# Extra transposes of the identity on TensorE during its long waits in a fused two-layer decoder kernel

## The chip, the cores and the metric

One core of one Trainium2 chip. The metric is the device time of one launch in microseconds (us), the median over runs of the same kernel. Engines are named as the profile does: PE is TensorE (PEld its weight loads), DVE is VectorE, ACT is ScalarE, POOL is GpSimd, SP is SyncE, which only issues DMAs.

## What is computed

Eight sequences of 256 tokens with 256 features (f32) go through two post-norm decoder layers:

```python
x = ln(x + attn0(x))                 # 8 query heads of 128, one shared K and V
x = ln(x + xattn0(x, ctx, ctx))      # one head, masked by length, then W and b
x = ln(x + ffn0(x))                  # rmsnorm, 16-head attention, residual,
                                     # rmsnorm, 8 experts, top 2 of them
x = ln(x + scan(x) @ w_out.T + b)    # linear recurrence over the tokens
x = ln(x + xattn1(ctx, ctx, x))      # 16 heads
x = ln(x + ffn1(x))                  # one expert of 8 per sequence, by its mean
```

## The kernel before

All engines run one program each, written out by hand in the order of execution; semaphores order them against each other. An instruction of PE that waits holds back everything behind it on PE.

**First layer** (`first_phase` and `second_phase`, lines 1073 to 1241). Bodies b = 0 to 9 overlap three stages of three sequences: the eight heads of sequence b, the cross attention of b-1, and the end of b-2 (out-projection, routing). In body 8 there are no heads any more (only the cross attention and the 16-head attention of sequence 7 and the end of sequence 6), and in body 9 only the end of sequence 7. There PE waits often, above all for DVE. `first_phase` has steps i = 0 to 10. XATT (line 1127) is the product with the values of the cross attention, N2T (line 1130) the transposes of the second rmsnorm, LOGIT (line 1133) the gate, QM and KM (lines 1139 and 1141) the projections of the 16-head attention, `ranks` (line 1062) the position of each token within its expert. `second_phase` runs the four quads Q (four heads each): `score` (line 1010), the maxima over keys on DVE, `turn_max` (line 1035, transposes of the maxima), `scoreT` (line 1022, the scores again, transposed, with the maximum subtracted), the exponentials on ACT, `weighted` (line 1043) and `turn_back` (line 1054).

**Plan** (DVE, lines 1700 to 1738). After the last ranks DVE works out in a chain of 14 steps, each with an increment of the semaphore `plan`, which 39 slots of 128 rows belong to which expert. At step 11 SP may load the first slot. PE waits for `plan` at 11, for the expert weights, and then for the rows of slot 0 (`slot_x`, line 1244).

**Slots** (lines 1244 to 1296). Each of 39 slots: two transposes (line 1248), up-projections (`slot_up`), four transposes, down-projection (`slot_down`).

**Second layer** (lines 1327 to 1434). POOL gathers the expert rows of a sequence with four indirect DMAs (`gather`, line 681), DVE combines them (`comb`, up to line 1769) and norms them (`x3_ok`). Bodies b = -2 to 10, each of four windows. `window(Q, before, after)` (line 1327) issues `score` of quad Q, `weighted` of Q-2, `before()`, `scoreT` of Q-1, `turn_max` of Q, `turn_back` of Q-2 and `after()`. `a0` transposes x3 (X3T), `b1` (line 1386) is the product after the scan (SSM, it waits for `scan_ok`), `a3` (line 1408) projects half of the keys (K0H), transposes x4 (X4T, it waits for `x4_ok`) and projects half of the queries (Q0H).

**Banks.** [...] Each of the lists WA, FA, WC and FC hands out two of them by the parity of the index (TURN is even in WA and WC); `W.free(pe, c, i)` waits until the previous content of the bank of (c, i) has been copied out, `W.full` until PE has filled it, `W.out` until (c, i) itself has been copied out. Banks 0 to 3 (`hs_ps`, `sc_ps`, `pt_ps`) belong to the scores and are free in the plan.

Almost every matmul is recorded at line 966, the helper `mm`. An f32 matmul leaves two records in the profile, and its records and those of a transpose are both called MATMUL; those whose first operand is s_ident are the transposes (line 991 in `turn`, 1040 in `turn_max`, 1059 in `turn_back`, 1094 for the probabilities, 1248 and 1265 in the slots).

Of the kernel before, what the change touches and what calls it, by code (L numbers as in the profile page):

```python
# [12 lines left out]
P = 128  # L13
B = 8
# [27 lines left out]
def build(nc, A, out):  # L42
    with ExitStack() as ctx:
# [40 lines left out]
        ident = sb("ident", [P, P])  # L84
# [222 lines left out]
        plan = sem("plan")  # L307
# [14 lines left out]
        gi = sem("gi")  # L322
# [62 lines left out]
        def has(c):  # L385
            return 0 <= c < B

        def quad(Q):
            return 0 <= Q < QUADS
# [574 lines left out]
        def _(pe):  # L964
# [21 lines left out]
            def turn(W, b, i, src):  # L986

                W.free(pe, b, i)
                for t in range(T2):
                    for d in range(D2):  # L990
                        ins = pe.transpose(W.ps(i)[:, d, t * P:(t + 1) * P], src[:, t, d * P:(d + 1) * P], ident[:])  # L991
                W.fill(ins, i)
# [61 lines left out]
            def turn_back(H, Q):  # L1054
# [4 lines left out]
                    ins = pe.transpose(H.W.ps(BACK)[:, t, 0:P], H.OTq[:, Q % 2, t * P:(t + 1) * P], ident[:])  # L1059
                H.W.fill(ins, BACK)  # L1060

            def ranks(c):

                pe.wait_ge(cnt_ok, c + 1)
                FA.free(pe, c, RANK)
                rk = FA.ps(RANK)[:, 0, :]
                mm(rk[:, 0:E], upper[:], cnt[:, 0, :], 0, 1)
                mm(rk[:, E:2 * E], upper[:], cnt[:, 1, :], 0, 2)
                mm(rk[:, E:2 * E], ones[:], cnt[:, 0, :], 1, 2)
                mm(rk[:, 2 * E:3 * E], ones[:], cnt[:, 0, :], 0, 2)  # L1070
                FA.fill(mm(rk[:, 2 * E:3 * E], ones[:], cnt[:, 1, :], 1, 2), RANK)

            def first_phase(b):
                heads, cross, route = has(b), has(b - 1), has(b - 2)
                for i in range(H0 + 3):
                    if heads and i < H0:
                        if i == 0:
                            need(pe, m_exp, 2 * NQ * (b - 1))
                            FA.out(pe, b, P0)
                        if i % 2 == 0:  # L1080
                            FA.out(pe, b, (P1, P2, P3, P4)[i // 2])
                        if i >= 2:
                            pe.wait_ge(expd, H0 * b + i - 1)
                        for t in range(T2):
                            ins = mm(sc_ps[i % 2][:, t, :], QT[:, i, t * P:(t + 1) * P], KT[:], 0, 1)
                        ins.then_inc(scores, 1)
                    if heads and 2 <= i < H0 + 2:
                        k = i - 2
                        pe.wait_ge(normed, H0 * b + k + 1)
                        if k >= 2:  # L1090
                            pe.wait_ge(turned_sb, H0 * b + k - 1)
                        for t in range(T2):
                            for m in range(T2):
                                ins = pe.transpose(pt_ps[k % 2][:, m, t * P:(t + 1) * P],
                                                   probs[k % 3][:, t, m * P:(m + 1) * P], ident[:])
                        ins.then_inc(turned, 1)
                    if heads and i >= 3:
                        k = i - 3
                        pe.wait_ge(turned_sb, H0 * b + k + 1)
                        WA.free(pe, b, AV + k)  # L1100
                        for m in range(T2):
                            ins = mm(WA.ps(AV + k)[:, 0, :], V[:, m, :], probsT[k % 2][:, m, :], m, T2)
                        WA.fill(ins, AV + k)

                    if route and i == 0:
                        turn_back(HA, 4 * (b - 2) + 3)
                    if cross and i == 0:
                        FA.out(pe, b - 1, X1T)
                        FA.free(pe, b - 1, XSC)
                        for t in range(T2):  # L1110
                            for d in range(D2):
                                ins = mm(FA.ps(XSC)[:, t, :], tT[:, d, t * P:(t + 1) * P], cT[:, d, :], d, D2)
                        FA.fill(ins, XSC)
                    if route and i == 1:

                        WA.out(pe, 4 * (b - 2) + 3, BACK)
                        turn(FA, b - 2, OMT, On)
                    if route and i == 2:
                        FA.out(pe, b - 2, OMT)
                        lin(FA, b - 2, PROJ, nT, wom)  # L1120
                    if cross and i == 2:
                        pe.wait_ge(x_exp, b)
                        turn(FA, b - 1, XTU, r)
                    if cross and i == 3:
                        FA.out(pe, b - 1, XTU)
                        FA.out(pe, b - 1, CTXW)
                        lin(FA, b - 1, XATT, tT, cW)
                    if route and i == 5:
                        pe.wait_ge(n2_ok, b - 1)
                        turn(FA, b - 2, N2T, n2)  # L1130
                    if route and i == 6:
                        FA.out(pe, b - 2, N2T)
                        lin(FA, b - 2, LOGIT, nT, wg, E)
                    if cross and i == 7:
                        pe.wait_ge(n1_ok, b)
                        turn(FA, b - 1, N1T, r)
                    if cross and i == 8:
                        FA.out(pe, b - 1, N1T)
                        linT(FA, b - 1, QM, wqm, nT)
                    if cross and i == 9:  # L1140
                        linT(FA, b - 1, KM, wkm, nT)
                    if route and i == 9:
                        ranks(b - 2)
                    if cross and i == 10:
                        lin(WA, b - 1, VM, nT, wvm)
# [13 lines left out]
            def second_phase(b):  # L1159
# [17 lines left out]
                    score(HA, q, quiet)  # L1177
                if this:
                    outer(b, 0, 6)
                if heads:  # L1180
                    turn_max(HA, q)
                    score(HA, q + 1, maxed(q))
                if this:
                    outer(b, 6, 12)
                if heads:
                    scoreT(HA, q, maxed(q + 1))
                    turn_max(HA, q + 1)
# [89 lines left out]
            def expert_of(s):  # L1277
                return pe.value_load(slot_e[0:1, s:s + 1], min_val=0, max_val=E - 1)

            pe.wait_ge(plan, 11)  # L1280
            pe.wait_ge(wM_in, 48 * B)
            slot_x(0)
            now = expert_of(0)
            slot_up(0, now)
# [42 lines left out]
            def window(Q, before, after):  # L1327

                def tops(p):
                    if Q < QUADS:  # L1330
                        pe.wait_ge(m_max, 2 * (QUADS + Q) + (p + 1))

                def raised(p):
                    if Q >= 2:
                        pe.wait_ge(m_exp, 2 * (QUADS + Q - 2) + (p + 1))

                if quad(Q):
                    if Q % NQ == 0:
                        FC.out(pe, Q // NQ, K0H)
                        FC.out(pe, Q // NQ, Q0H)  # L1340
                    if Q % NQ == 2:
                        FC.out(pe, Q // NQ, K1H)
                        FC.out(pe, Q // NQ, Q1H)
                    score(HC, Q, raised)
                if quad(Q - 2):
                    if (Q - 2) % NQ == 0:
                        FC.out(pe, (Q - 2) // NQ, V1)
                    weighted(HC, Q - 2)
                before()
                if quad(Q - 1):  # L1350
                    scoreT(HC, Q - 1, tops)
                if quad(Q):
                    turn_max(HC, Q)
                if quad(Q - 2):
                    turn_back(HC, Q - 2)
                after()

            def body(b):
# [25 lines left out]
                        ffn_down(b - 3, 1, 1)  # L1384

                def b1():
                    if has(b + 1):
                        pe.wait_ge(scan_ok, b + 2)
                        lin(FC, b + 1, SSM, yT, wout)
                    if has(b - 2):  # L1390
                        ffn_up(b - 2, 0)
# [16 lines left out]
                def a3():  # L1408
                    if has(b + 1):
                        pe.wait_ge(cT_in, 16 * B + 16 * (b + 2))  # L1410
                        halfT(b + 1, K0H, 0, wk1, cT)
                        pe.wait_ge(x4_ok, b + 2)
                        turn(FC, b + 1, X4T, x4)
                    if has(b - 2):
                        ffn_up(b - 2, 3)
                    if has(b + 1):
                        FC.out(pe, b + 1, X4T)
                        halfT(b + 1, Q0H, 0, wq1, x4T)
# [11 lines left out]
                window(4 * b + 3, a3, b3)  # L1430

            pe.wait_ge(wC_in, 16 * 7)
            for b in BODIES:
                body(b)

# [530 lines left out]
```

## Time and profile before

| | us |
|---|---|
| median of 3 runs | 1277.49 |
| lowest and highest run | 1276.88, 1278.41 |
| the profiled execution | 1277.55 |
| its span | 1275.8 |
| PE busy in the span | 1149.3 (90%) |
| DVE, ACT, POOL busy | 606.1, 512.0, 191.4 |
| mean granted clock of TensorE | 0.957 |

The span reaches from the first to the last instruction; the 1.75 us to the execution's own time lie around it. [...] The busy time of PE is modelled from the starts of its matmuls, so a group of N records ends later than its last column is streamed.

### The profile page before, as it was taken

How to read it: one execution, taken by the hardware profiler on the slowest of the kernel's cores; microseconds unless marked ns; L12 is line 12 of the kernel's file. 1: busy time of each engine (PE TensorE's matmuls, PEld its weight loads, DVE VectorE, ACT ScalarE, POOL GpSimd, SP SyncE). 2: the span in 40 equal slices, each digit the busy share in tenths (PEclk: the TensorE clock that was granted, in tenths of full speed). 3: DMA queues.
4: the chain of work that ended last, by engine and by line, in shares of the span. 5: the costliest groups of instructions: out<-in, count | busy, mean ns of one | idle time of the engine just before them, and what ended most of it. 6: DMA issues, size and time to landing. Idle time of an engine off the chain costs nothing. (4 is left out here: it accounts for less than half of the span.)

```text
span 1275.8 us, 20671 instructions
## 1 busy us (share of the span) xinstructions
PE 1149.3 (90%) x7306; PEld 831.9 (65%) x7306; DVE 606.1 (48%) x2162; ACT 512.0 (40%) x1297; POOL 191.4 (15%) x255
## 2 busy tenths in 40 slices
PE   7999999999999999967499999993898999999986
PEld 6777777777777777654265665652566677667765
DVE  3254646565554646453321111114667666676531
ACT  4345545353545454312122222221445554455541
POOL 0101121212111112120100000005122212221010
PEclk9999999999999999977699999995888999999999
DMA  6202011020202010031111111112013213302222
GB/s 211 75 1 75 14 45 52 26 75 26 74 18 75 26 67 22 21 127 37 40 42 51 42 46 46 47 41 73 19 38 109 68 59 100 117 21 81 71 87 87
DMA packets 48437, 74.94 MB, mean 59 GB/s; under 512 B 7378, under 2 KB 34642, under 8 KB 47186
## 3 DMA queue, kind: packets, MB, share of 16 engines
q1 hardware_dynamic: 45266, 65.23, 15.9%
q0 software_dynamic: 3072, 8.39, 2.2%
q8 instruction: 62, 1.02, 0.3%
q14 instruction: 37, 0.30, 0.1%
HBM read 56.95 MB, written 16.65 MB: 58 GB/s over the span
## 5 line engine op out<-in xcount | busy, mean ns | idle before, releaser
L966 PE MATMUL bank<-s_w,s_tT 128*128 x312 | 142.8, 601 | 0.6 <-ACT s_tT L860 0.6
L887 ACT ACTIVATE s_w<-bank,s_mcol 128x256 f32<-128x256 f32 x256 | 96.9, 488 | 57.6 <-PE bank L966 57.2
L1788 DVE CUSTOM_DVE_ANT_0 s_w<-bank,s_ki 128x256 f32<-128x256 f32 x256 | 90.5, 418 | 19.4 <-PE bank L966 19.4
L966 PEld LDWEIGHTS bank<-s_w,s_tT 128*128 128x128 f32 x312 | 57.2, 193 | 58.3 <-issue 58.3
L739 ACT ACTIVATE s_probs<-bank,s_nmax 128x256 f32<-128x256 f32 x128 | 59.4, 470 | 83.2 <-DVE s_nmax L1620 83.2
L966 PE MATMUL bank<-s_xT,s_wq 128*128 128x256 f32 x320 | 81.0, 395 | 4.3 <-ACT s_xT L757 3.3
L966 PEld LDWEIGHTS bank<-s_xT,s_wq 128*128 128x128 f32 x320 | 60.9, 198 | 15.8 <-ACT s_xT L757 4.1
L966 PE MATMUL bank<-s_probsT,s_V 128*128 128x256 f32 x256 | 68.5, 391 | 2.5 <-ACT s_probsT L801 1.4
L966 PE MATMUL bank<-s_KT,s_QT 128*128 128x256 f32 x256 | 66.6, 384 | 1.1 <-ACT s_probs L739 1.1
L1620 DVE TENSOR_REDUCE s_nmax<-bank 128x2 f32<-128x512 f32 x64 | 44.0, 688 | 43.4 <-PE bank L966 42.7
L966 PE MATMUL bank<-s_wo,s_OT 128*128 128x256 f32 x256 | 60.4, 385 | 0.7 <-ACT s_OT L805 0.7
L1744 DVE TENSOR_TENSOR s_KTo<-bank,s_QTe 128x512 f32<-128x512 f32 x20 | 13.8, 691 | 88.4 <-ACT s_QTe L865 88.4
L966 PEld LDWEIGHTS bank<-s_wo,s_OT 128*128 128x128 f32 x256 | 46.9, 190 | 11.2 <-issue 5.7
L966 PEld LDWEIGHTS bank<-s_KT,s_QT 128*128 128x128 f32 x256 | 46.1, 190 | 8.8 <-issue 3.9
L966 PEld LDWEIGHTS bank<-s_probsT,s_V 128*128 128x128 f32 x256 | 43.6, 190 | 10.6 <-ACT s_probsT L801 6.5
L1661 DVE TENSOR_REDUCE s_nmp_e<-bank 128x2 f32<-128x512 f32 x64 | 39.7, 684 | 22.6 <-PE bank L966 22.6
L1744 DVE TENSOR_TENSOR s_VmP<-bank,s_KTe 128x512 f32<-128x512 f32 x19 | 13.1, 691 | 78.2 <-ACT s_KTe L865 78.2
L966 PE MATMUL bank<-s_KTe,s_QTe 32*128 32x256 f32 x512 | 46.0, 416 | 4.4 <-ACT s_w L887 2.3
L768 ACT ACTIVATE s_probs<-bank 128x512 f32<-128x512 f32 x32 | 17.4, 595 | 79.6 <-PE bank L966 79.6
L966 PE MATMUL bank<-s_probs,s_KTo 32*128 32x256 f32 x512 | 45.2, 415 | 4.0 <-DVE s_nmp_e L1788 3.0
L671 POOL DMA_INDIRECT rows_by_expert<-s_n,s_posu x32 | 32.1, 1002 | 110.4 <-DVE s_posu L1587 103.1
L1661 DVE TENSOR_REDUCE s_nmp_o<-bank 128x2 f32<-128x512 f32 x64 | 39.7, 684 | 14.7 <-PE bank L966 14.7
(284 smaller groups left out, 2341.9 us busy)
## 6 DMA issues: line engine op xcount, KB each, us to landing
s_w<-in_w SPq DMA_DIRECT2D x24, 512.0 KB, 5.5
s_x<-rows_by_expert SPq DMA_DIRECT2D x39, 128.0 KB, 2.0
expert_out<-s_nT SPq DMA_DIRECT2D x39, 128.0 KB, 1.7
s_cT<-in_cT SPq DMA_DIRECT2D x16, 256.0 KB, 2.8
s_QT<-in_W SPq DMA_DIRECT2D x16, 256.0 KB, 4.0
s_OT<-in_W SPq DMA_DIRECT2D x4, 1024.0 KB, 6.3
s_w<-in_W SPq DMA_DIRECT2D x16, 256.0 KB, 3.8
s_w<-in_W SPq DMA_DIRECT2D x4, 1024.0 KB, 6.3
```

Of the source, the lines that this page charges most:

```text
L671: g.indirect_dma_start(rows_d, bass.IndirectOffsetOnAxis(ap=posu[:, j:j + 1], axis=0), n2[:, t, :], None).then_inc(scattered, 16)
L739: ins = a.activation(probs[i % 3][:, t, :], sc_ps[i % 2][:, t, :], ACT.Exp, bias=nmax[:, i % 4, t:t + 1], accum_out=rs0[:, i % 3, t:t + 1])
L768: ins = a.activation(ring0[4 * (Q % 2) + g], hs_ps[g][:], ACT.Exp)
L887: ins = a.activation(ring1[4 * (Q % 2) + g][:, t, :], hs_ps[g][:, t, :], ACT.Exp, bias=mcol[:, c, t:t + 1])
L966: return pe.matmul(o, l, rh, start=(k == 0), stop=(k == n - 1))
L1620: v.tensor_reduce(nmax[:, i % 4, :], sc_ps[i % 2][:], AX.X, ALU.max, negate=True).then_inc(smax, 1)
L1661: ins = v.tensor_reduce(nmp[Q % 2][:, :, 32 * g + spare], hs_ps[g][:], AX.X, ALU.max, negate=True)
L1744: v.tensor_tensor(hid[s % 2], bank[3 + 2 * (s % 2)][:].rearrange("p a b -> p (a b)"), gate[s % 2], ALU.mult).then_inc(b_hid, 1)
L1788: ins = v.tensor_tensor_reduce(junk[g][:, t, :], hs_ps[g][:, t, :], mask1[:], -1.0, BIG, ALU.add, ALU.min, nmp[Q % 2][:, t, 32 * g + spare ...
```

## The change

PE gets helpers that transpose the 128x128 identity into the first quarter of a bank; nobody reads the result, and the bank is written again by its next owner. `awake` issues n of them, `awake_in` first waits until the bank is free. They are placed ahead of waits: in bodies 8 and 9 of the first layer (72 transposes), in the plan (58), ahead of the second layer (56), and in its first bodies (20 ahead of SSM, 16 ahead of X4T, 32 in the windows of quads 0 to 7), 254 in all. In the plan and ahead of the second layer PE also gets waits for intermediate steps (`plan` at 1, 4, 6 and 9; `gi`, `yk_in`, `comb`). Nothing is removed, and no other engine is touched.

```diff
--- before.py
+++ after.py
@@ -1059,6 +1059,16 @@
                     ins = pe.transpose(H.W.ps(BACK)[:, t, 0:P], H.OTq[:, Q % 2, t * P:(t + 1) * P], ident[:])
                 H.W.fill(ins, BACK)
 
+            def awake(bk, n):
+
+                for _ in range(n):
+                    pe.transpose(bk[:, 0, 0:P], ident[:], ident[:])
+
+            def awake_in(W, c, i, n):
+
+                W.free(pe, c, i)
+                awake(W.ps(i), n)
+
             def ranks(c):
 
                 pe.wait_ge(cnt_ok, c + 1)
@@ -1121,10 +1131,16 @@
                     if cross and i == 2:
                         pe.wait_ge(x_exp, b)
                         turn(FA, b - 1, XTU, r)
+                    if b == B and i == 3:
+                        awake_in(FA, b - 1, XATT, 6)
                     if cross and i == 3:
                         FA.out(pe, b - 1, XTU)
                         FA.out(pe, b - 1, CTXW)
                         lin(FA, b - 1, XATT, tT, cW)
+                    if b == B and i == 5:
+                        awake_in(FA, b - 2, N2T, 16)
+                    if b == B + 1 and i == 5:
+                        awake_in(FA, b - 2, N2T, 20)
                     if route and i == 5:
                         pe.wait_ge(n2_ok, b - 1)
                         turn(FA, b - 2, N2T, n2)
@@ -1139,6 +1155,8 @@
                         linT(FA, b - 1, QM, wqm, nT)
                     if cross and i == 9:
                         linT(FA, b - 1, KM, wkm, nT)
+                    if b == B + 1 and i == 9:
+                        awake_in(FA, b - 2, RANK, 10)
                     if route and i == 9:
                         ranks(b - 2)
                     if cross and i == 10:
@@ -1177,11 +1195,15 @@
                     score(HA, q, quiet)
                 if this:
                     outer(b, 0, 6)
+                if b == B:
+                    awake_in(WA, q, TURN, 12)
                 if heads:
                     turn_max(HA, q)
                     score(HA, q + 1, maxed(q))
                 if this:
                     outer(b, 6, 12)
+                if b == B:
+                    awake_in(WA, q + 1, TURN, 8)
                 if heads:
                     scoreT(HA, q, maxed(q + 1))
                     turn_max(HA, q + 1)
@@ -1277,8 +1299,11 @@
             def expert_of(s):
                 return pe.value_load(slot_e[0:1, s:s + 1], min_val=0, max_val=E - 1)
 
-            pe.wait_ge(plan, 11)
+            for step in (1, 4, 6, 9, 11):
+                pe.wait_ge(plan, step)
+                awake(bank[0], 10)
             pe.wait_ge(wM_in, 48 * B)
+            awake(bank[0], 8)
             slot_x(0)
             now = expert_of(0)
             slot_up(0, now)
@@ -1347,6 +1372,10 @@
                         FC.out(pe, (Q - 2) // NQ, V1)
                     weighted(HC, Q - 2)
                 before()
+                if 0 <= Q < 8:
+                    if Q > 0:
+                        HC.W.out(pe, Q - 1, TURN)
+                    awake_in(WC, Q, TURN, 4)
                 if quad(Q - 1):
                     scoreT(HC, Q - 1, tops)
                 if quad(Q):
@@ -1384,6 +1413,8 @@
                         ffn_down(b - 3, 1, 1)
 
                 def b1():
+                    if -1 <= b < 1:
+                        awake_in(FC, b + 1, SSM, 10)
                     if has(b + 1):
                         pe.wait_ge(scan_ok, b + 2)
                         lin(FC, b + 1, SSM, yT, wout)
@@ -1409,6 +1440,8 @@
                     if has(b + 1):
                         pe.wait_ge(cT_in, 16 * B + 16 * (b + 2))
                         halfT(b + 1, K0H, 0, wk1, cT)
+                        if -1 <= b < 1:
+                            awake_in(FC, b + 1, X4T, 8)
                         pe.wait_ge(x4_ok, b + 2)
                         turn(FC, b + 1, X4T, x4)
                     if has(b - 2):
@@ -1430,6 +1463,13 @@
                 window(4 * b + 3, a3, b3)
 
             pe.wait_ge(wC_in, 16 * 7)
+            awake(bank[0], 16)
+            pe.wait_ge(gi, 1)
+            awake(bank[0], 12)
+            pe.wait_ge(yk_in[0], 32)
+            awake(bank[0], 12)
+            pe.wait_ge(comb, 1)
+            awake(bank[0], 16)
             for b in BODIES:
                 body(b)
```

## Rows read from the trace of the kernel before

**Rows 1.** Page of the profile, its first line

```profile
span 1275.8 us, 20671 instructions
```

**Rows 2.** Windows: stretches at the lower granted clock

```profile
core 0: us, PE busy (x) PEld busy (x) DVE busy (x) ACT busy (x) POOL busy (x), PEclk, DMA share, GB/s
...
548.70:558.80 10.10, 7.47 (x24) 5.95 (x25) 5.77 (x29) 1.53 (x4) 2.24 (x3) 0.50 0.02 5
...
569.20:579.30 10.10, 8.94 (x56) 5.59 (x60) 5.12 (x9) 2.55 (x5) 0.00 (x0) 0.50 0.74 245
...
593.10:599.80 6.70, 4.91 (x13) 3.52 (x14) 0.56 (x3) 0.87 (x2) 0.00 (x0) 0.50 0.01 2
...
604.70:612.90 8.20, 5.29 (x22) 4.70 (x22) 2.29 (x18) 0.89 (x3) 0.00 (x0) 0.50 0.26 80
...
883.20:900.20 17.00, 12.20 (x54) 8.08 (x54) 10.99 (x35) 4.36 (x9) 7.74 (x11) 0.50 0.21 54
...
931.00:937.70 6.70, 6.70 (x24) 4.70 (x28) 2.99 (x8) 3.17 (x9) 2.63 (x4) 0.50 0.16 50
```

**Rows 3.** Timeline of PE, end of the first layer: start, us, engine, line, [idle before]

```profile
542.28 0.60 PE L991 MATMUL bank<-s_ident,s_r 128*128 128x128 f32 x4
...
544.35 1.97 PE L966 MATMUL bank<-s_cW,s_tT 128*128 128x256 f32 x8 [1.47 <-DVE s_h L1520]
...
549.50 1.11 PE L991 MATMUL bank<-s_ident,s_n 128*128 128x128 f32 x4 [3.19 <-DVE s_n L1531]
...
567.37 0.44 PE L1040 MATMUL bank<-s_ident,s_nmp_e 128*128 128x128 f32 x2 [2.56 <-DVE s_nmp_e L1661]
...
567.74 1.16 PE L966 MATMUL bank<-s_KTo,s_QTo 32*128 32x256 f32 x16
...
570.36 3.18 PE L966 MATMUL bank<-s_probs,s_KTe 32*128 32x256 f32 x16 [1.46 <-DVE s_nmp_o L1661]
...
580.37 0.38 PE L1059 MATMUL bank<-s_ident,s_nT 128*128 128x128 f32 x2
```

**Rows 4.** Windows: two stretches at the full clock

```profile
61.00:64.00 3.00, 1.70 (x12) 1.36 (x12) 2.20 (x7) 3.00 (x13) 0.00 (x0) 1.00 0.42 159
...
962.00:965.00 3.00, 2.58 (x24) 1.73 (x28) 2.76 (x10) 2.23 (x9) 0.00 (x0) 1.00 0.09 19
```

**Rows 5.** Timeline of PE, two groups of transposes inside the first of these stretches

```profile
61.70 0.66 PE L1094 MATMUL bank<-s_ident,s_probs 128*128 128x128 f32 x4 [0.64 <-DVE s_probs L1629]
...
63.01 0.65 PE L991 MATMUL bank<-s_ident,s_r 128*128 128x128 f32 x4 [0.65 <-ACT s_r L794]
```

**Rows 6.** Timeline of PE and DVE, last tokens, plan, first slots

```profile
604.73 1.11 PE L991 MATMUL bank<-s_ident,s_n 128*128 128x128 f32 x4 [4.52 <-DVE s_n L1531]
...
614.27 0.28 DVE L1706 TENSOR_TENSOR s_tcmp<-s_run,s_thr 128x128 f32<-128x128 f32 x1
...
624.55 0.66 PE L1248 MATMUL bank<-s_ident,s_x 128*128 128x128 f32 x2 [11.68 <-DMA s_x<-rows_by_expert]
...
625.78 6.06 PE L966 MATMUL bank<-s_w,s_tT 128*128 x8 [0.56 <-ACT s_tT L860]
...
633.81 3.60 PE L966 MATMUL bank<-s_w,s_tT 128*128 x8
```

**Rows 7.** Timeline of DVE, PE and POOL, beginning of the second layer

```profile
869.99 0.48 DVE L1768 SCALAR_TENSOR_TENSOR s_r<-s_mask,s_pk_all,s_r 128x256 f32<-128x256 f32 x1
...
873.50 1.08 PE L991 MATMUL bank<-s_ident,s_x 128*128 128x128 f32 x4 [13.95 <-issue]
...
876.91 3.37 PE L966 MATMUL bank<-s_wx,s_nT 128*128 128x256 f32 x8 [2.33 <-DVE s_nT L1845]
...
878.36 1.41 POOL L696 TENSOR_TENSOR s_xb<-s_x,s_bx 128x256 f32<-128x256 f32 x2
...
880.39 0.69 DVE L1813 TENSOR_TENSOR s_r<-bank,s_xb 128x512 f32<-128x512 f32 x1 [3.53 <-PE bank L966]
...
917.50 0.60 PE L991 MATMUL bank<-s_ident,s_x 128*128 128x128 f32 x4
```

## The prediction

> **What bounds the kernel now.** I read the page first: the span is 1275.8 us [rows 1], the profiled execution took 1277.55 and the median is 1277.49, so a sum against the one stands for the other. PE is busy for 90% of the span, and nearly all of it passes at the full clock. [...] Last I read what PE did ahead of each fall: it had waited, 3.19 us before the transposes at 549.50, 2.56 before those at 567.37 [rows 3], 13.95 before 873.50 [rows 7]. [...] The questions are whether transposes keep and bring back the clock, how much of the doubled speed reaches the end, and what the 254 new instructions cost where no wait covers them.
>
> **Price of one transpose.** At the full clock four take 0.60 and two 0.38, so one more costs (0.60 - 0.38) / 2 = 0.11 us. At the half clock four take 1.11 [rows 3] and two 0.66 [rows 6]: 0.225 each.
>
> **Do they count?** In the stretch 61 to 64 PE is busy 1.70 us, of which 0.66 + 0.65 are eight transposes [rows 4, 5], so matmuls fill only 0.4 us of three; the clock stays at 1.00. In 962 to 965 PE is busy 2.58 us with 24 records [rows 4], all of them matmuls, and right behind, at 965.1, the clock falls. I read this as: transposes count for keeping the clock. The weak side is that the records of 962 to 965 are matmuls of 32 rows or 32 columns, several of which run at once. No row shows a rise after transposes alone; I carry over the one from the other.
>
> [...]
>
> **Step 1: six transposes ahead of XATT (body 8).** XATT starts at 544.35, after a wait of 1.47 for DVE's h (line 1520) [rows 3], and that is the copy that frees its bank. The new ones wait for the same, so nothing covers them: 6 x 0.11 = +0.66. DVE's r (cross attention) waits for XATT, and n2 and x2 come behind it on DVE, so the whole chain shifts. The 16 ahead of N2T (1.8 us) fit into the wait of 3.19 [rows 3] even when XATT ends later. I take the clock to hold here, but behind N2T PE has little to do until QM (the gate's matmuls have 8 columns), so it may well fall again before QM. I credit only 0.2: net **+0.5** (bounds -1.5, if QM runs at full clock, and +0.7).
>
> **Step 2: quads of sequence 7.** 12 transposes go into the wait of 2.56 before 567.37, 8 into the one of 1.46 before 570.36 [rows 3]: 1.3 and 0.9 us, covered. Then 569.2 to 579.3 runs at 1.00. scoreT took 3.18 with 16 records where the same shape took 1.16 at the full clock (567.74) [rows 3], and PE's busy 8.94 us [rows 2] could shrink by 4.5. The exponentials of ACT and the maxima of DVE stand between and don't get faster; I take a little over half: **-2.5** (bounds 0 and -4.5).
>
> **Step 3: end of sequence 7.** From 593.1 PE works at half clock [rows 2]. Here almost each group is on the path, since PE and DVE hand one sequence to and fro. At full clock PE's 4.91 in 593.1 to 599.8 (PROJ above all) would give back 2.4, and its 5.29 in 604.7 to 612.9 (N2T, LOGIT, ranks) some 2.4 more [rows 2]. The gaps ahead of PROJ get no transposes, those ahead of N2T (20 in 4.52 [rows 6]) and ranks (10) do. I take half of 4.8: **-2.4** (bounds +0.6, for transposes at 0.225 that don't fit their gaps, and -4.8).
>
> **Step 4: the plan.** Plan step 1 (line 1706) ends at 614.55 and slot 0's rows are there at 624.55 [rows 6], whatever PE does. 58 transposes at 0.225 are 13.1 us and would end at 627.6, 3.1 late. Issued back to back, though, they are as dense as the matmuls before any rise, so I expect the clock to come back within them; with some 26 at 0.225 and 32 at 0.11 they take 9.4 and end at 624.0, in time. Slot 0 then runs at full clock: 3.60 in place of 6.06 for 8 records, and 0.38 in place of 0.66 [rows 3, 6]: **-2.7** (bounds +3.1 and -2.7).
>
> **Step 5: ahead of the second layer.** The 16 after the last slot and the 12 + 12 at `gi` and `yk_in` lie in the 13.95 us of wait before 873.50 [rows 7]. The 16 behind `comb` (DVE line 1768, until 870.47 [rows 7]) take 3.6 at half clock and end at 874.1: **+0.5** if the clock has fallen by then, which I expect, as 12 transposes between two waits are thin.
>
> **Step 6: first bodies.** SSM takes 3.37 at 876.91 [rows 7]; at full clock it is done 1.4 earlier, but the DVE addition behind it (line 1813, at 880.39) needs POOL's xb, which ends at 879.77 behind four gathers [rows 7], so only 0.6 arrives. In 883.2 to 900.2 PE is busy 12.20 of 17.0 [rows 2], of which 6.1 could go; DVE's 10.99 there holds part of it. I take 3.7: together -4.3 (bounds 0 and -7.5). The stretch 931.0 to 937.7 (6.70 busy, 3.3 to gain) I count half, -1.5.
> Against it stand transposes that no wait covers at b = 0 and 1, where the clock is full: 10 ahead of SSM, whose `scan_ok` is long there (+1.1), 8 ahead of X4T, which starts at 917.50 with no idle time before it [rows 7] (+0.9), and 4 each in the windows of quads 1, 3, 5, 6 and 7 (+1.7 after what their waits for maxima cover; those of 0, 2 and 4 are hidden): +3.7. Net **-2.1** (bounds +3.7 and -7.1).
>
> The waits moved forward in PE's queue (bank free of SSM, X4T, TURN) are for copies that are done by then or that the next instruction needs anyway: 0. Slots and steady bodies are bound by PE, so an earlier start of them reaches the end in full. Code for 254 more transposes: no row prices it; between 0 and +1, I take 0, since PE waits where they stand.
>
> **Sum:** 0.5 - 2.5 - 2.4 - 2.7 + 0.5 - 2.1 = -8.7. 1277.55 - 8.7 = **1268.8 us**.
>
> **Rivals.** *The clock only falls elsewhere*: transposes count, but the falls move to the gaps between them, and the uncovered ones are paid. Steps 2, 3 and 6 give half, step 4 all: 0.5 - 1.2 - 1.2 - 2.7 + 0.5 + 0.8 = -3.3, 1274.2 us. For it: step 1 and 3 leave gaps, and the fall at 965.1 lies behind the last helper. Against it: steps 2 and 4 have few such gaps.
> *Transposes hold nothing*: every fall stays, and PE pays 0.66 (XATT) + 0.6 (N2T and ranks at 0.225) + 3.1 (plan) + 0.5 (`comb`) + 3.7 (bodies) = +8.6, 1286.1 us. For it: after a fall no row shows the clock coming back by transposes. Against it: [rows 4, 5]. It decides in the plan: slot 0 would be late by 3 us. [...]
> *They hold the clock but don't bring it back*: 0.66 - 2.5 - 1.2 + 0.6 + 3.1 + 0.5 + 3.7 - 1.5 = +3.4, 1280.9 us, slower. For it: no row shows a rise by transposes.
>
> **Numbers.** A difference of 0.2% (2.6 us) is about what a measurement here tells from none. Forecast 0.60, falls elsewhere 0.17, hold only 0.14, nothing 0.09. Faster by over 0.2%: 0.60 less a tail of 0.02, plus 0.14 of the second, plus 0.03 of the third = 0.75. Slower: 0.09 + 0.07 = 0.16 less a little = 0.15; within: 0.10. The forecast's own range is 1261 (every fall at the helpers gone, steps 2 and 3 whole) to 1274. The range must hold 8 in 10 and so takes in the two nearer rivals: 1261 to 1281.
>
> **What would show it.** Granted clock 1.00 from 549 on for a while, through 569 to 579, and at slot 0, whose 8 records then take about 3.6; scoreT behind the new transposes near 1.2; XATT 0.66 later after h; SSM of body -1 under 2 us; in body 0 SSM and X4T 1.1 and 0.9 later than their data. The clock at 0.50 through the plan's transposes, or slot 0's first transposes later than about 10 us after plan step 1, would prove the forecast wrong.

## The result and the profile after

| | before | after |
|---|---|---|
| median of the comparison, 4 runs each | 1277.95 us | 1270.51 us |
| lowest and highest | 1276.88, 1278.65 | 1269.37, 1271.29 |
| the profiled execution | 1277.55 | 1271.24 |
| its span | 1275.8 | 1269.4 |
| mean granted clock | 0.957 | 0.98 |

The ratio is 0.9942, with a 95% interval of 0.9925 to 0.9959: 7.4 us faster by the medians, 6.3 by the two profiled executions. The forecast was 8.7 faster, 1268.8 us.

The page of the changed kernel, its span, its busy times and the granted clock by 40 slices:

```profile
span 1269.4 us, 21185 instructions
...
PE 1169.5 (92%) x7560; PEld 856.0 (67%) x7560; DVE 606.5 (48%) x2162; ACT 512.8 (40%) x1297; POOL 191.5 (15%) x255
...
PEclk9999999999999999989899999998898999999999
```

PE is busy for 20 us more than in the table of before, and the kernel is 6 us faster: here PE's busy time by itself does not tell how long the kernel takes. The granted clock tells more. It is a share of full speed and stands at 1.00 or 0.50 in each of the 14 traces; its mean goes from 0.957 to 0.98. The stretches at 0.50 that are left (windows of the changed kernel; columns as in [rows 2]; both traces have one more at their end, from 1272.3 in before and 1266.2 in the changed kernel, behind the last matmul, where it costs nothing):

```profile
552.90:563.00 10.10, 8.06 (x23) 6.34 (x23) 3.39 (x21) 2.20 (x5) 1.37 (x2) 0.50 0.00 0
604.10:614.20 10.10, 8.09 (x39) 7.90 (x39) 6.39 (x36) 0.30 (x2) 1.93 (x2) 0.50 0.09 30
870.40:873.60 3.20, 3.20 (x11) 2.73 (x10) 0.47 (x1) 0.00 (x0) 2.64 (x4) 0.50 0.31 87
884.00:890.70 6.70, 5.92 (x18) 4.35 (x18) 4.63 (x21) 0.84 (x2) 5.24 (x6) 0.50 0.32 91
904.50:911.20 6.70, 6.70 (x44) 3.71 (x40) 3.89 (x19) 2.60 (x7) 1.41 (x2) 0.50 0.00 0
921.60:924.80 3.20, 2.66 (x21) 1.48 (x14) 2.17 (x11) 0.38 (x1) 1.95 (x4) 0.50 0.33 112
962.50:969.20 6.70, 6.70 (x28) 4.57 (x24) 3.21 (x14) 3.09 (x9) 3.28 (x4) 0.50 0.64 177
```

These are 46.7 us in all. Before, the falls and rises stood at 548.6 to 558.9, 569.1 to 579.4, 593.0 to 599.8, 603.3 to 630.6, 862.7 to 879.7, 883.1 to 900.2, 930.9 to 937.8 and 965.1 to 975.3, some 106 us in all. So more than half of the time at half clock is gone: the stretch of the quads and that of PROJ wholly, and of the one from 603.3 to 630.6 the part over most of the plan and slot 0. But two are new, 904.5 to 911.2, in which PE never idles, and 921.6 to 924.8.

The end of the first layer, as PE's timeline of the changed kernel shows it (start, busy time, engine, line, instruction, operands and count, in brackets the idle time ahead and what ended it; L1065 are the new transposes):

```profile
543.19 0.60 PE L991 MATMUL bank<-s_ident,s_r 128*128 128x128 f32 x4
545.18 0.87 PE L1065 MATMUL bank<-s_ident 128*128 128x128 f32 x6 [1.38 <-DVE s_h L1560]
545.89 1.89 PE L966 MATMUL bank<-s_cW,s_tT 128*128 128x256 f32 x8
547.62 1.91 PE L1065 MATMUL bank<-s_ident 128*128 128x128 f32 x16
550.98 0.66 PE L991 MATMUL bank<-s_ident,s_n 128*128 128x128 f32 x4 [1.45 <-DVE s_n L1571]
...
556.90 3.78 PE L966 MATMUL bank<-s_nT,s_wqm 128*128 128x256 f32 x8 [0.93 <-ACT s_nT L784]
560.47 3.19 PE L966 MATMUL bank<-s_nT,s_wkm 128*128 128x256 f32 x8
...
570.16 0.44 PE L1040 MATMUL bank<-s_ident,s_nmp_e 128*128 128x128 f32 x2 [1.10 <-DVE s_nmp_e L1701]
570.53 1.16 PE L966 MATMUL bank<-s_KTo,s_QTo 32*128 32x256 f32 x16
571.62 1.09 PE L1065 MATMUL bank<-s_ident 128*128 128x128 f32 x8
573.14 2.24 PE L966 MATMUL bank<-s_probs,s_KTe 32*128 32x256 f32 x16 [0.43 <-DVE s_nmp_o L1701]
...
580.74 0.38 PE L1059 MATMUL bank<-s_ident,s_nT 128*128 128x128 f32 x2
...
595.74 1.99 PE L966 MATMUL bank<-s_wom,s_nT 128*128 128x256 f32 x8 [0.69 <-ACT s_nT L757]
...
602.26 0.66 PE L991 MATMUL bank<-s_ident,s_n 128*128 128x128 f32 x4 [2.34 <-DVE s_n L1571]
...
611.43 7.93 PE L1065 MATMUL bank<-s_ident 128*128 128x128 f32 x58 [1.74 <-DVE s_tcmp L1746]
621.19 0.44 PE L1270 MATMUL bank<-s_ident,s_x 128*128 128x128 f32 x2 [1.84 <-DMA s_x<-rows_by_expert]
622.19 3.69 PE L966 MATMUL bank<-s_w,s_tT 128*128 x8 [0.56 <-ACT s_tT L860]
```

Held against [rows 3], the transposes of N2T take 0.66 in place of 1.11, but QM and KM take 3.78 and 3.19 where such groups take 1.99 and 1.89 at full clock (QM and KM in e8_lean_more): the fall came later than before (552.9, not 548.6) and now covers both of them. The quads behind run at full clock (1.00 from 563.1 to 604.1). PROJ takes 1.99. In the plan PE issues 58 transposes in 7.93 us, still waits 1.84 for the rows of slot 0, and slot 0 takes 3.69 where it took 6.06 [rows 6].

I laid the starts of the same groups of the two traces side by side; each difference is the changed kernel's start less that of before:

| group | before | after | difference |
|---|---|---|---|
| XTU (ahead of every change) | 542.28 | 543.19 | +0.9 |
| `turn_max`, quad 0 of sequence 7 | 567.37 | 570.16 | +2.8 |
| `turn_back` | 580.37 | 580.74 | +0.4 |
| slot 0, transposes | 624.55 | 621.19 | -3.4 |
| slot 1, up-projections | 633.81 | 627.86 | -6.0 |
| X3T of the first sequence | 873.50 | 867.94 | -5.6 |
| X4T of body 0 | 917.50 | 913.18 | -4.3 |
| last record | 1275.77 | 1269.40 | -6.4 |

The plan begins 3.1 earlier. So by steps: +0.9 that is there before the first changed place, a difference between two executions; +1.9 for step 1, -2.4 for step 2, -3.5 for step 3, -2.8 for step 4, +0.5 along the slots, and -1.0 for steps 5 and 6 together. These are the steps of one execution; the part on why the prediction was right shows which of them other traces repeat.

In the second layer (PE's timeline of the changed kernel):

```profile
865.02 1.97 PE L1065 MATMUL bank<-s_ident 128*128 128x128 f32 x16 [2.06 <-DVE s_r L1808]
867.94 0.66 PE L991 MATMUL bank<-s_ident,s_x 128*128 128x128 f32 x4 [0.95 <-DVE s_x L1506]
869.61 1.79 PE L1065 MATMUL bank<-s_ident 128*128 128x128 f32 x10 [1.01 <-ACT s_tT L919]
871.19 3.14 PE L966 MATMUL bank<-s_wx,s_nT 128*128 128x256 f32 x8
...
896.15 1.25 PE L1065 MATMUL bank<-s_ident 128*128 128x128 f32 x10
...
901.15 0.66 PE L1065 MATMUL bank<-s_ident 128*128 128x128 f32 x4
902.79 1.13 PE L966 MATMUL bank<-s_probs,s_KTo 32*128 32x256 f32 x8 [0.98 <-DVE s_nmp_e L1828]
...
912.31 1.04 PE L1065 MATMUL bank<-s_ident 128*128 128x128 f32 x8
```

The 16 transposes behind `comb` run at full clock (1.97) and still leave 0.95 of wait: they cost nothing. SSM at 871.19, however, takes 3.14, since the clock fell at 870.3. The ones at 896.15 and 912.31 stand ahead of work that waits for nothing, and are paid; the four at 901.15 cost nothing, as the group behind them still waits 0.98. The difference to before is -8.4 at 891.9 (V1 of body 0), shrinks to -4.3 at X4T over these and the half-clock stretch from 904.5, grows to -7.5 again where before had its stretch from 930.9, and is -6.5 at 971.2, behind the stretch that each trace has from 962.5 or 965.1.

### The profile page after: what moved, and what is told of

Same layout as the page of the kernel before. It is cut to its first block and busy times, and to the rows that moved or that the text cites. A ratio compares the mean times of both kernels' runs of the same rounds, so it can differ in the third digit from the quotient of the medians.

```text
span 1269.4 us, 21185 instructions
## 1 busy us (share of the span) xinstructions
PE 1169.5 (92%) x7560; PEld 856.0 (67%) x7560; DVE 606.5 (48%) x2162; ACT 512.8 (40%) x1297; POOL 191.5 (15%) x255
```

## The experiments

My theory: transposes of the identity both hold and bring back the clock; the gains of the places add up; those no wait covers cost what they take. The rivals: that they don't count as activity; that the new waits in PE's queue do something by themselves; that the fall only moves. A time stands beside the ratio to the kernel before in the same comparison; as the median of before went from 1277.75 to 1279.4 over the comparisons, the ratios are what can be held against each other. Edits are against the changed kernel.

**e1_first, e2_plan, e3_second, e4_waits: one place at a time, and none.** With a count of 0 the waits of a helper stay and its transposes go. e1_first keeps steps 1 to 3:

```diff
-                awake(bank[0], 10)
+                awake(bank[0], 0)
-            awake(bank[0], 8)
+            awake(bank[0], 0)
...
-                    awake_in(WC, Q, TURN, 4)
+                    awake_in(WC, Q, TURN, 0)
...
```

> Keeps the 72 transposes of the first layer alone; all waits stay, the other 182 transposes go. My theory (the two traces set side by side: step 1 costs 1.9 us, step 2 gives 2.4, step 3 gives 3.5): 4.0 us faster than before, about 1273.9. Rival, that the gain of the first layer depends on the plan's transposes too or that a gained place is lost again at the next fall: within 1.5 us of before. Rival, transposes hold nothing: 1.3 us slower.

e2_plan keeps the 58 of the plan alone:

```diff
-                        awake_in(FA, b - 1, XATT, 6)
+                        awake_in(FA, b - 1, XATT, 0)
...
             pe.wait_ge(comb, 1)
-            awake(bank[0], 16)
+            awake(bank[0], 0)
```

> Keeps the 58 transposes of the plan alone. The clock is at 0.50 when they begin, as in the kernel before, so this tells whether transposes alone bring it back. My theory: they do, slot 0's eight records take about 3.6 us in place of 6.06, and the time falls by 2.7 us to about 1275.2. Rival, they can only hold it: the clock stays at 0.50, they run at 0.225 each, slot 0 is about 3 us late and the time rises by 3 us.

e3_second keeps those of the second layer alone:

```diff
-                        awake_in(FA, b - 2, N2T, 16)
+                        awake_in(FA, b - 2, N2T, 0)
...
-                awake(bank[0], 10)
+                awake(bank[0], 0)
```

> Keeps the 124 transposes ahead of and in the second layer. My theory: gain at the first SSM and the first quads of 4 us or more, about 3.7 us given back by transposes that no wait covers and by a new fall near quad 2, so only 1.0 us faster than before, about 1276.9. Rival, the second layer gains as forecast before the result (1.6) or more: 1275 to 1276. Rival, the uncovered ones cost more than the gain: slower than before by 1 us or more.

e4_waits has count 0 everywhere (the edits of e1_first and e2_plan in one):

```diff
-                        awake_in(FC, b + 1, SSM, 10)
+                        awake_in(FC, b + 1, SSM, 0)
...
```

> No transpose at all, but every wait that the change adds or moves forward. My theory: the waits are for things that are done or needed anyway, so the time is that of before within 0.5 us. Rival, the waits themselves cost: slower by 1 us or more, and the change would gain as much more without them.

| | median us (range) | ratio [interval] | by the medians | last record in the trace |
|---|---|---|---|---|
| e1_first | 1274.82 (1273.14 to 1276.03) | 0.9970 [0.9959, 0.9981] | -2.9 | -1.5 |
| e2_plan | 1275.17 (1273.57 to 1279.83) | 0.9986 [0.9975, 0.9997] | -2.6 | -4.0 |
| e3_second | 1275.17 (1272.88 to 1280.97) | 0.9986 [0.9974, 0.9998] | -2.6 | -4.0 |
| e4_waits | 1278.90 (1277.22 to 1279.95) | 1.0009 [1.0000, 1.0017] | +1.2 | -0.1 |

By the ratios the three places give 3.8, 1.8 and 1.8 us, together the 7.4 of the whole change; by the medians they make 8.1: they add up, within what can be measured. e1_first gave about the 4.0 that I had expected of it by its ratio, and less by its median; e3_second gave more than the 1.0 by either. The last column stands for one execution each, and that was the slowest of seven in e1_first and the fastest of ten in e2_plan. The waits alone give nothing; that they cost about 1 us is possible by the interval, and the trace doesn't show it (its falls and rises stand where those of before do, within 1 us, but for a rise at 896.5 in place of 900.2 and one more stretch at half clock from 910.2). The expectation for e4_waits missed by that.

e2_plan is the sharpest look at the mechanism. Its windows (columns as before) and PE's timeline:

```profile
613.40:616.20 2.80, 2.76 (x13) 2.77 (x14) 2.61 (x8) 0.00 (x0) 1.92 (x2) 0.50 0.13 47
616.30:623.20 6.90, 5.04 (x46) 4.80 (x44) 3.86 (x12) 0.00 (x0) 2.07 (x3) 1.00 0.24 76
```

```profile
613.44 7.90 PE L1065 MATMUL bank<-s_ident 128*128 128x128 f32 x58 [1.74 <-DVE s_tcmp L1746]
623.27 0.44 PE L1270 MATMUL bank<-s_ident,s_x 128*128 128x128 f32 x2 [1.93 <-DMA s_x<-rows_by_expert]
624.27 3.69 PE L966 MATMUL bank<-s_w,s_tT 128*128 x8 [0.56 <-ACT s_tT L860]
```

PE comes into the plan at half clock, issues nothing but transposes from 613.44, and the clock is back at 616.3 and still full at slot 0, over a wait of 1.93. In e4_waits, which has the same waits and no transposes, the clock stays at 0.50 until 630.3. The trace of before could not show this.

**e7_matmul: real matmuls in place of the transposes.** One f32 matmul stands for each pair of transposes, so that the two kinds can be held against each other at the same count of records.

```diff
-                for _ in range(n):
-                    pe.transpose(bk[:, 0, 0:P], ident[:], ident[:])
+                for _ in range(n // 2):
+                    mm(bk[:, 0, 0:P], ident[:], ident[:], 0, 1)
```

> Every extra transpose pair is replaced by one f32 matmul of the identity with itself into the same bank (two records of 128 columns each, so about the same PE time). My theory: a transpose counts for the clock about like a matmul of the same time, so the time stays within 1 us of the changed kernel (1269.5 to 1271.5) and the plan ends with the clock at 1.00 in both. [...]

1270.80 us (1268.28 to 1276.62), ratio 0.9948 [0.9930, 0.9965], against 0.9942 for the changed kernel: no difference can be told. PE's timeline of this version:

```profile
611.74 9.70 PE L966 MATMUL bank<-s_ident 128*128 128x128 f32 x58 [1.74 <-DVE s_tcmp L1746]
...
622.61 3.69 PE L966 MATMUL bank<-s_w,s_tT 128*128 x8 [0.56 <-ACT s_tT L860]
```

Slot 0 takes 3.69 either way. The 58 records even take 9.70 rather than 7.93, as the clock came back later (618.0, in the changed kernel 614.3). So in this kernel no run tells a transpose from a matmul of its size by what it does to the clock.

**e5_lean: without the uncovered transposes.** Gone are the 6 at XATT, those of body 0 ahead of SSM and X4T, and those in the windows of quads 1, 3, 5, 6 and 7.

```diff
-                        awake_in(FA, b - 1, XATT, 6)
+                        awake_in(FA, b - 1, XATT, 0)
...
-                if 0 <= Q < 8:
+                if Q in (0, 2, 4):
...
-                    if -1 <= b < 1:
+                    if b == -1:
                         awake_in(FC, b + 1, SSM, 10)
...
-                        if -1 <= b < 1:
+                        if b == -1:
                             awake_in(FC, b + 1, X4T, 8)
```

> The changed kernel without the 44 transposes that no wait covers (6 ahead of XATT, 10 ahead of SSM and 8 ahead of X4T of body 0, 4 each in the windows of quads 1, 3, 5, 6 and 7). My theory: they are paid in full (0.6 + 1.1 + 0.9 + 5 x 0.5 = 5.1 us of PE time in the trace of the changed kernel) and hold the clock in only part of that, so without them the kernel is 2 to 4 us faster than the changed kernel: 1267 to 1269. Rival, they buy the clock that they cost: within 1 us of the changed kernel, 1269.5 to 1271.5. Rival, falls return at about 903 and 930: slower than the changed kernel.

1267.77 us (1266.59 to 1268.64), ratio 0.9920 [0.9907, 0.9932]: as expected, 0.0022 or 2.8 us below the changed kernel's ratio (the two intervals overlap a little). In the trace XATT comes 1.9 earlier than in the changed kernel and the last record 4.6, but 1.3 of both is there before the first changed place (XTU at 541.88, not 543.19), a difference between two executions; 0.6 at XATT is the price of the six. By the ratios the uncovered transposes cost somewhat more than they gave.

**e11_no_windows: only the transposes in the windows taken out.**

```diff
-                    awake_in(WC, Q, TURN, 4)
+                    awake_in(WC, Q, TURN, 0)
```

> The changed kernel without the 32 transposes in the windows of quads 0 to 7 alone. My theory: five of the eight windows pay 0.53 us each and the clock holds little longer for it, so without them it is 1 to 2.5 us faster than the changed kernel: 1268 to 1269.5. Rival, they are what keeps the clock up from 925 to 960: slower than the changed kernel by 1 us or more.

1272.61 us (1270.46 to 1274.73), ratio 0.9955 [0.9941, 0.9970], and 0.9942 with them. I had expected it to be faster, and it isn't: the 32 cost about what they give. In its trace the stretch that the changed kernel has from 921.5 to 924.9 runs from 920.2 to 930.4, in windows whose transposes are missing. This does not say which of the eight groups are worth it; e5_lean, which keeps three of them, suggests that only some are.

**e6_more, e8_lean_more: fill the short waits ahead of QM and KM.** In the changed kernel three short waits were left empty around the fall at 552.9: one of 0.69 us just ahead of it, and those of 1.11 and 0.93 behind it. The edit fills these with 19 transposes and puts 10 more into the wait ahead of N2T; the two parts were not tried one without the other.

```diff
-                        awake_in(FA, b - 2, N2T, 16)
+                        awake_in(FA, b - 2, N2T, 26)
...
+                    if b == B and i == 6:
+                        awake_in(FA, b - 2, LOGIT, 5)
...
+                    if b == B and i == 7:
+                        awake_in(FA, b - 1, N1T, 8)
...
+                    if b == B and i == 8:
+                        awake_in(FA, b - 1, QM, 6)
```

> The changed kernel with 29 more transposes in body 8: 26 in place of 16 ahead of N2T, and 5, 8 and 6 in the short waits ahead of LOGIT, N1T and QM. My theory: the clock fell at 552.9 because PE had little to do between N2T and QM; with these it holds, QM and KM take 3.7 us in place of 6.6, and the kernel is 2.5 us faster than the changed kernel, about 1268. Rival, the short waits are too short for them and they delay N1T and QM by as much as they give: within 1 us of the changed kernel.

e8_lean_more has this and the edit of e5_lean:

> Both edits together: without the 44 uncovered transposes, with the 29 in body 8. My theory: the two gains add, 1265 to 1267. Rival, without the 6 ahead of XATT the clock falls before N2T again, and only the gain of the lean version is left.

e6_more: 1265.82 us (1263.43 to 1272.07), ratio 0.9910 [0.9892, 0.9929], more than expected. e8_lean_more: 1263.27 (1262.64 to 1263.37), ratio 0.9883 [0.9869, 0.9898]. Against the changed kernel the one edit brings 0.0022, the other 0.0032, both 0.0059: they add. PE's timeline of e8_lean_more:

```profile
545.87 3.00 PE L1065 MATMUL bank<-s_ident 128*128 128x128 f32 x26
549.23 0.66 PE L991 MATMUL bank<-s_ident,s_n 128*128 128x128 f32 x4 [0.35 <-DVE s_n L1577]
...
553.10 0.66 PE L991 MATMUL bank<-s_ident,s_r 128*128 128x128 f32 x4 [0.55 <-DVE s_r L1515]
...
554.69 1.99 PE L966 MATMUL bank<-s_nT,s_wqm 128*128 128x256 f32 x8 [0.28 <-ACT s_nT L784]
556.52 1.89 PE L966 MATMUL bank<-s_nT,s_wkm 128*128 128x256 f32 x8
```

QM and KM take 3.9 together, where they took 7.0 in the changed kernel, and each group of transposes ends ahead of the data it waits beside: the 26 leave 0.35 of the wait.

e6_more lost something in another place. Its plan has the same 58 transposes, and they leave only 1.29 of wait, less than in the changed kernel (1.84) and in e2_plan (1.93). Yet here the clock fell, at 618.4, within slot 0:

```profile
617.21 0.44 PE L1276 MATMUL bank<-s_ident,s_x 128*128 128x128 f32 x2 [1.29 <-DMA s_x<-rows_by_expert]
618.21 5.39 PE L966 MATMUL bank<-s_w,s_tT 128*128 x8 [0.56 <-ACT s_tT L860]
```

So of step 4 it got 0.9 us and not 2.8. How long the last wait is does not decide alone whether the clock holds over it.

**e10_no_plan: e8_lean_more without the 58 of the plan.**

```diff
-                awake(bank[0], 10)
+                awake(bank[0], 0)
...
-            awake(bank[0], 8)
+            awake(bank[0], 0)
```

> The same version (without the uncovered transposes, with those in body 8), less the 58 transposes of the plan. My theory: they lie wholly in a wait and their worth is slot 0 at the full clock, so it is 2.7 us slower than that version, about 1266.0. Rival, with a clock that is up before the plan slot 0 would be fast anyway or they delay slot 0's rows: within 1 us of it.

1267.20 us (1264.34 to 1271.19), ratio 0.9908 [0.9889, 0.9926], 0.0025 or 3.2 us above e8_lean_more (the intervals overlap a little). In its trace PE waits 11.62 ahead of slot 0, and slot 0 takes 5.92, in e8_lean_more 3.69. Step 4 is worth about what the prediction gave it, 2.7 us, in a kernel with other clocks around it too.

**e9_full, e12_full_plan: fill every gap.** e9_full puts transposes into the gaps of `turn_back`, PROJ and LOGIT of sequence 7 as well, and more of them ahead of the second layer:

```diff
-                        awake_in(FA, b - 2, N2T, 20)
+                        awake_in(FA, b - 2, N2T, 34)
...
-                        awake_in(FA, b - 2, RANK, 10)
+                        awake_in(FA, b - 2, RANK, 14)
...
+                if b == B:
+                    awake(W_BANK[0], 8)
...
             pe.wait_ge(gi, 1)
-            awake(bank[0], 12)
+            awake(bank[0], 38)
             pe.wait_ge(yk_in[0], 32)
-            awake(bank[0], 12)
+            awake(bank[0], 28)
```

> The version without the uncovered transposes and with those in body 8, and 90 more in waits that still had room: 8 and 6 ahead of turn_back and weighted at the end of body 8, 5 each ahead of turn_back, OMT and PROJ of body 9, 34 in place of 20 ahead of N2T, 5 ahead of LOGIT, 14 in place of 10 ahead of ranks, 38 in place of 12 behind `gi` and 28 in place of 12 behind `yk_in`. My theory: the falls near 589, 603 and 862 go, PROJ takes 2.0 us in place of 3.8, SSM 2.0 in place of 2.3, ranks 1.2 in place of 2.3: 3 us faster than that version, about 1260.3. Rival, the additions do not fit their waits and pay what they give: within 1 us of it, 1262.3 to 1264.3.

1266.74 us (1266.46 to 1267.18), ratio 0.9903 [0.9886, 0.9921]: 6 us worse than expected, and not better than e8_lean_more. Its trace names a place. First PE's timeline, then the windows of the same stretch:

```profile
606.35 8.22 PE L1065 MATMUL bank<-s_ident 128*128 128x128 f32 x58 [1.74 <-DVE s_tcmp L1758]
618.06 0.69 PE L1282 MATMUL bank<-s_ident,s_x 128*128 128x128 f32 x2 [3.49 <-DMA s_x<-rows_by_expert]
619.31 6.01 PE L966 MATMUL bank<-s_w,s_tT 128*128 x8 [0.56 <-ACT s_tT L860]
```

```profile
606.00:614.50 8.50, 8.15 (x58) 7.98 (x58) 6.84 (x22) 0.00 (x0) 4.08 (x4) 0.80 0.19 64
614.60:617.10 2.50, 0.00 (x0) 0.00 (x0) 0.00 (x0) 0.00 (x0) 0.00 (x0) 1.00 0.04 10
617.20:624.00 6.80, 5.38 (x8) 2.39 (x9) 0.00 (x0) 1.67 (x2) 0.00 (x0) 0.50 0.17 52
```

The 58 transposes end 3.49 us ahead of the rows, the clock falls in that wait, at 617.2, and slot 0 takes 6.01: step 4 is lost. e12_full_plan differs in one number:

```diff
             pe.wait_ge(wM_in, 48 * B)
-            awake(bank[0], 8)
+            awake(bank[0], 34)
```

> The version with 90 more transposes, and 34 in place of 8 in the last group of the plan. In the trace of that version the plan's transposes ran faster, ended 3.5 us before the rows of slot 0 came, the clock fell at 617.2 and slot 0's eight records took 6.01. My theory: that is why it lost 3 us against the version without the 90; with the gap filled slot 0 takes 3.7 and the kernel is 2.5 us faster than it, about 0.988 of the kernel before. Rival, the loss lies in the other places (the SSM of body -1 waits for POOL, the waits at the end of body 8 are full): slot 0 is fast and the ratio stays near 0.990.

1262.77 us (1262.02 to 1265.6), ratio 0.9875 [0.9854, 0.9897], 0.0028 below e9_full (the intervals overlap a little). PE's timeline:

```profile
603.92 11.05 PE L1065 MATMUL bank<-s_ident 128*128 128x128 f32 x84 [1.73 <-DVE s_tcmp L1758]
615.56 0.44 PE L1282 MATMUL bank<-s_ident,s_x 128*128 128x128 f32 x2 [0.58 <-DMA s_x<-rows_by_expert]
616.62 3.70 PE L966 MATMUL bank<-s_w,s_tT 128*128 x8 [0.62 <-ACT s_tT L860]
```

84 transposes end 0.58 ahead of the rows, and slot 0 takes 3.70: the lost step is back. With e8_lean_more this is the fastest version; their intervals overlap widely, so by the times the further transposes of e9_full bring nothing that can be told. By the traces, one of each, they do bring something: PROJ of sequence 7 takes 2.0 in e12_full_plan and 3.8 in e8_lean_more, and the plan begins 3.2 earlier, counted from XTU. But 1.8 us of it is lost again in both e9_full and e12_full_plan. SP issues the load of slot 0 when step 11 of the plan is done and, what the account of the kernel above leaves out, when all rows are scattered (line 542 of before). The scattered rows come last: in before step 11 ends 5.5 us after the plan's first step starts, the load is issued after 8.1. It is 8.1 in 12 of the 14 traces, and 10.0 and 9.8 in these two, where DVE's chain and POOL's four scatters (line 671) take the same time as elsewhere (step 11 ends 5.5 after the first step starts, the last scatter is issued at 4.9) but the last of them needs 4.3 and 4.2 us from issue to landing rather than 2.6. Why it lands later stays open.

## Why the prediction was right, and where it was not

**Whether transposes count** was argued from one stretch at full clock, and that they bring the clock back had no row at all. Both are shown now: e2_plan for the rise (at 616.3, after 2.9 us of transposes alone), e7_matmul for no difference to matmuls that can be told, e4_waits for it not being the waits (0.50 there until 630.3). With this the rivals "hold nothing" (1286.1) and "hold but don't bring back" (1280.9) fall.

**Step 1** came out furthest from its forecast: +0.5 forecast, +1.9 in the trace. The price of the six was right (XATT is 0.6 later than XTU's shift explains). What the step said of the clock, that it "may well fall again before QM", came true, but I booked it as no gain where here it is a loss of 1.3: before, the fall at 548.6 was over by KM (QM 3.68, KM 1.89); the later fall, at 552.9, spans both (3.78 and 3.19). That is one execution, though. Three other versions have the same groups on PE up to there (e7_matmul with matmuls for transposes), and all three fall ahead of QM too, but in e1_first and e7_matmul the clock is back at 560.6 and 559.9, KM takes 2.00 and 1.89, and step 1 costs 0.7 and 0.6, near the forecast; in e11_no_windows it costs 1.7. From the trace of e1_first:

```profile
560.40 2.00 PE L966 MATMUL bank<-s_nT,s_wkm 128*128 128x256 f32 x8
...
595.20 3.44 PE L966 MATMUL bank<-s_wom,s_nT 128*128 128x256 f32 x8 [0.69 <-ACT s_nT L757]
```

So a fall that has moved costs what happens to stand under it. This is the rival "the clock only falls elsewhere", true in this step and in the first bodies. e6_more and e8_lean_more show that it was the waits left empty between N2T and QM, or ahead of N2T: with both filled, QM and KM run at full clock (1.99 and 1.89 in both traces), and the kernel gains 0.0032 of its time (the intervals of e6_more and of the changed kernel overlap a little).

**Step 2**: -2.5 forecast, -2.4 in the trace, and -2.4 in each of the nine other traces with these transposes. **Step 3**: -2.4 forecast, -3.5 in the trace. I took half of 4.8; here it was nearly three quarters, since PROJ (1.99) and N2T (0.66) run wholly at full clock and each is on the path between DVE's steps. In e11_no_windows it is -3.4, but in e1_first and e7_matmul, where PROJ runs at half clock (3.44 and 3.78), it is -1.4 and -1.5: the forecast lies between the two. **Step 4**: -2.7 forecast, -2.8 in the trace and -2.6 to -2.7 in five others (e2_plan, e5_lean, e7_matmul, e8_lean_more, e11_no_windows). Its working held in kind: the clock comes back within the transposes. The 26 at half clock were my estimate, and no row shows them; in the trace 13 stand in 611.40 to 614.20 and the clock is back at 614.3, so they ended after 7.93 us rather than 9.4, and left 1.84 of wait; e9_full and e10_no_plan show slot 0 when the step fails (6.01 and 5.92), and e6_more that it can fail with a wait of 1.29.

**Step 5**: +0.5 forecast, 0 in the trace: the clock had not fallen ahead of `comb`. **Step 6**: -2.1 forecast; for steps 5 and 6 together -1.6, and -1.0 was read. That is close, but not by its own terms. SSM was to be under 2 us and took 3.14. The stretch from 883.2 was to be gone and shrank to 884.0 to 890.7, a new one came at 904.5, the one from 930.9 went. The cost of the uncovered transposes was real, as e5_lean shows with 2.8 us for most of them and the six of step 1, but e11_no_windows says that those in the windows by themselves pay for themselves about evenly, so the +1.7 I booked for them was not a net loss.

**The sum** of the terms is +1.9 - 2.4 - 3.5 - 2.8 + 0.5 - 1.0 = -7.3, and -6.4 with the 0.9 that was there before the first changed place. The waits moved forward were set to 0; 0 to 2 us is what e4_waits leaves, and a small cost of them stays open. The 0.5 lost along the slots has no term in the prediction, and its cause stays open too. That the sum came within 1.3 us of the measured 7.4 is in part luck: step 1 came out 1.4 worse than forecast and step 3 came out 1.1 better.

## What to carry to other kernels

Filler on TensorE paid here where the wait ends later than the filler does and where work that the end waits for stands right behind; where no wait covered it, it cost more than it gave (e5_lean), or about as much (e11_no_windows). Size it at the full-clock price (0.11 us each here) up to the moment when the data come, and size it anew whenever something ahead gets faster: filler that ended 3.5 us early lost what it was put in for (e9_full against e12_full_plan), and in e6_more a wait of 1.3 was enough for that, where 1.8 and 1.9 did no harm in others. Fill the short waits between it and the matmuls as well (e8_lean_more). A fall of the clock that is put off is not one that is avoided (here 548.6 became 552.9): look at what runs behind the new place of the fall before you book a gain, and read a step from more than one trace.

## What was not expected of the hardware

The falls and rises of the clock are not at the same places in versions that are alike up to there. e2_plan and e4_waits have the same instructions up to the plan, and the stretches at half clock are 551.4 to 558.2 and 595.8 to 599.2 in the one, 548.4 to 558.6 and 592.7 to 599.6 in the other, though their groups on PE start within 1 us of each other. Within some versions the times also spread more than those of before, 1273.57 to 1279.83 in e2_plan and 1272.88 to 1280.97 in e3_second, against 1276.10 to 1279.47 in the same comparison. The mean granted clock of each execution goes with its time: in e2_plan it is 0.965 in the fastest and 0.956 in the slowest of ten, in e3_second 0.968 to 0.974 in the four fastest and 0.962 to 0.964 in the four slowest of twelve. So the longer executions spend more of their time at half clock. Which of the falls differ between them is not shown, since each version has one trace.

In the changed kernel the clock was at 0.50 from 904.5 to 911.2 while PE was busy for all of the 6.70 us, and it fell there behind waits of 0.98 and 0.15 alone; before had no fall at this place, behind waits of 1.56 and 0.15 ahead of the same two groups. Here a busy PE does not show by itself that it works at full clock.
